# The end of a soft mixture of experts: three combine groups ahead of the last down-product, the rest by halves of the batches

### Which function is being tuned?

```python
def _L2_ffn_ref(x, ...):                 # 16 experts, 64 slots each
    x = _layernorm(x, norm_g, norm_b)
    se = _layernorm(slot_embeds, slot_g, slot_b) * scale
    logits = jnp.einsum('bnd,esd->bnes', x, se)
    dispatch = jax.nn.softmax(logits, axis=1)
    combine = jax.nn.softmax(logits.reshape(B, N, -1), axis=-1)
    slots = jnp.einsum('bnd,bnes->besd', x, dispatch)
    gate = jax.nn.gelu(jnp.einsum('besd,edf->besf', slots, Wg) + bg, approximate=False)
    up = jnp.einsum('besd,edf->besf', slots, Wu) + bu
    eout = jnp.einsum('besf,efo->beso', gate * up, Wd) + bd
    return jnp.einsum('bns,bso->bno', combine, eout.reshape(B, -1, 128))
...
x = x + _L2_ffn_ref(_layernorm(x), ...)
x = x + _L3_xattn_ref(_layernorm(x), ctx_1024, ctx_1024, ...)
```

### Which lines change?

The last odd logit sum (group 7) goes from GpSimd to VectorE. On TensorE the groups 0, 1 and 2 are combined for all batches between the last two down-products; the groups 3 to 7 follow the last one, first for batches 0 and 1, then for 2 and 3. VectorE takes each half's statistics right after that half's sums, and the attention's own pass over them falls away.

```diff
--- before.py
+++ after.py
@@ -91,7 +91,7 @@
     up_ps=4 * E1, dn_ps=4 * E1, acc=E1, done=1)
 per("m2", xpt=1, lt_ps=8, mx=8, ex=8, rz=8, ed=8, pd_ps=8, pd=8, sl_ps=8, sl_high=8, sl_low=8,
     gu_ps=2 * E2, gelu=2 * E2, ht=2 * E2, high=2 * E2 - LAST2, last=LAST2, low=2 * E2, dn_ps=8, es=8,
-    most=7, turn_ps=2, less=3, nmt=2, l_ps=1, even=4, odd=4, bd_ps=3, bd=3, gain=1, ctt=8, cm_ps=2, done=1)
+    most=7, turn_ps=2, less=3, nmt=2, l_ps=1, even=5, odd=3, bd_ps=3, bd=3, gain=1, ctt=8, cm_ps=2, done=2)
 per("m3", xx=1, xpt=3, xlo=1, ds_ps=1, top=7, up_ps=2 * E3,
     silu=2 * E3, sg=2 * E3, hm=2 * E3, high=2 * E3, low=2 * E3, dn_ps=2 * E3, acc=E3, stored=1)
 
@@ -539,7 +539,7 @@
                     share(k)
                 for n in range(2 * E2):
                     low(n)
-                    if n in (18, 21, 24, 27):
+                    if n in (18, 21, 24):
                         k = 1 + 2 * (n - 18) // 3
                         after("nmt", 2)
                         pool.tensor_tensor(CTT[:, k, :, :], CTT[:, k, :, :], NMB[:, :, :], ALU.add).then_inc(sem["m2_odd"], 1)
@@ -829,7 +829,7 @@
                         after("l_ps")
                         copy(NMB[:, :, :], bank4(LESS), "m2_nmt")
                 for k in range(8):
-                    after("odd" if k % 2 else "even", k // 2 + 1)
+                    after(*(("odd" if k % 2 else "even", k // 2 + 1) if k < 7 else ("even", 5)))
                     act.activation(CTT[:, k, :, :], CTT[:, k, :, :], ACT.Exp).then_inc(sem["m2_ctt"], 1)
 
             def m3():
@@ -1081,8 +1081,9 @@
                 def after(name, k=1):
                     dve.wait_ge(sem["at_" + name], v("at_" + name, k))
 
-                dve.wait_ge(sem[prev], 1)
-                stats(v, "at", 0, x)
+                if prev:
+                    dve.wait_ge(sem[prev], 1)
+                stats(v, "at", 0, x, begun=not prev)
                 if stage == "a2":
                     low_piece(last_pieces()[1])
                 norm(v, "at", 0, x)
@@ -1321,11 +1322,11 @@
                         after("less", 2)
                         dve.tensor_copy(HLF[:, :, 0], MXH)
                         dve.tensor_tensor(HLF[:, :, 1], MX4, MXH, ALU.subtract).then_inc(sem["m2_less"], 1)
-                    if j == 1 and 9 <= e < 13:
+                    if j == 1 and 9 <= e < 14:
                         if e == 9:
                             after("l_ps")
                             after("nmt", 2)
-                        k = 2 * (e - 9)
+                        k = 2 * (e - 9) if e < 13 else 7
                         dve.tensor_tensor(CTT[:, k, :, :], bank4(LESS), CTT[:, k, :, :], ALU.add).then_inc(sem["m2_even"], 1)
                     if j == 0 and e >= 6 and e % 2 == 0:
                         rows((e - 6) // 2)
@@ -1340,7 +1341,11 @@
                         at = (D + 1) * (b % 2)
                         last = dve.scalar_tensor_tensor(x[:, b, :], bank(2 + h, at, at + D), NR2[:, b:b + 1],
                                                         x[:, b, :], ALU.mult, ALU.add)
-                last.then_inc(sem["m2_done"], 1)
+                    last.then_inc(sem["m2_done"], 1)
+                    after("done", h + 1)
+                    for b in (2 * h, 2 * h + 1):
+                        last = dve.bn_stats(AST[:, b, :], x[:, b, :])
+                last.then_inc(sem["at_mv"], 1)
 
             def m3():
                 v = turn("m3")
@@ -1402,7 +1407,7 @@
             m1()
             attention("a2", "m1_done")
             m2()
-            attention("a3", "m2_done")
+            attention("a3", None)
             m3()
 
         @block.tensor
@@ -1931,18 +1936,26 @@
                     if n == 2 * 8:
                         after("nmt", 1)
                         mm(bank(LESS), ONB[:, :], NMT[0:2, 0:T], start=True, stop=True).then_inc(sem["m2_l_ps"], 1)
-                down(6)
-                down(7)
-                after("even", 4)
-                for k in range(8):
+                def combine(k, h):
+
                     after("es", k + 1)
                     after("ctt", k + 1)
-                    for b in range(NB):
+                    for b in (2 * h, 2 * h + 1):
                         at = (D + 1) * (b % 2)
-                        last = mm(bank(2 + b // 2, at, at + D + 1), CTT[:, k, b, :], ES[:, k, b, :],
+                        last = mm(bank(2 + h, at, at + D + 1), CTT[:, k, b, :], ES[:, k, b, :],
                                   start=(k == 0 and b % 2 == 0), stop=(k == 7 and b % 2 == 1))
-                        if k == 7 and b % 2 == 1:
-                            last.then_inc(sem["m2_cm_ps"], 1)
+                    return last
+
+                down(6)
+                after("even", 5)
+                for k in range(3):
+                    combine(k, 0)
+                    combine(k, 1)
+                down(7)
+                for h in range(2):
+                    for k in range(3, 8):
+                        last = combine(k, h)
+                    last.then_inc(sem["m2_cm_ps"], 1)
 
             def m3():
                 v = turn("m3")
```

### What did one profiled run look like?

The page is one execution under the profiler, slowest core; times in us unless marked ns, Lnnn a source line. Parts: engine busy times, 40 slices in busy tenths (PEclk is TensorE's granted clock), DMA queues, the critical chain, the costliest instruction groups (busy, mean ns, idle before and its releaser), DMA issues.

```text
span 335.3 us, 6803 instructions; the slowest of 8 cores (331.1 to 335.3 us)
## 1 busy us (share of the span) xinstructions
PE 280.1 (84%) x2685; PEld 198.6 (59%) x2685; DVE 217.0 (65%) x553; ACT 180.7 (54%) x377; POOL 126.9 (38%) x130
## 2 busy tenths in 40 slices
PE   1785598679999998988978789799798678899993
PEld 1652255336888885535665457688694467556662
DVE  3599854484777666455563765957705765668995
ACT  2230232725988883336733997666832579046551
POOL 3236194072000002025803540849902086225563
PEclk9998589999999999879858999999999955599999
DMA  7995000060156540000000000000000000000000
GB/s 154 294 325 204 1 0 1 2 231 21 27 226 244 202 183 0 2 0 2 3 3 0 0 0 2 3 2 2 3 2 0 2 2 3 2 0 1 2 2 31
DMA packets 3366, 18.30 MB, mean 55 GB/s; under 512 B 639, under 2 KB 895, under 8 KB 1799
## 3 DMA queue, kind: packets, MB, share of 16 engines
q1 hardware_dynamic: 3191, 17.63, 16.2%
q10 hardware_dynamic: 144, 0.25, 0.2%
HBM read 17.61 MB, written 0.26 MB: 53 GB/s over the span
## 4 chain that ended last, share of the span: by engine, by line
PE 56%; DVE 19%; ACT 11%; POOL 5%; issue 4%; DMA 3%; SPq 0%; DVEq 0%; ACTq 0%; POOLq 0%
PE PS L1811 9%; PE PS L1883 3%; ACT MA L761 3%; DMA ROW<-in_rows 3%; DVE MA L1116 2%; PE PS L1433 2%; PE PS L1959 2%; PE PS L1942 2%; PE PS L1804 2%; PE PS L1955 2%; PE PS L1956 2%; PE PS L1800 2%; PE PS L1801 2%; POOL MA L469 2%; PE PS L1437 2%
## 5 line engine op out<-in xcount | busy, mean ns | idle before, releaser
L403 POOL TENSOR_TENSOR ARS<-AVE,EXPO 128x4 f32<-128x4 f32 x8 | 8.5, 1062 | 78.1 <-DVE AVE L890 78.1
L499 POOL TENSOR_TENSOR MA<-MA 120x1024 f16<-120x1024 f32 x12 | 26.2, 2186 | 29.8 <-ACT MA L702 29.7
L1811 PEld LDWEIGHTS PS<-W,MA 128*128 128x128 f32 x256 | 33.0, 192 | 4.0
L1811 PE MATMUL PS<-W,MA 128*128 128x128 f32 x256 | 33.1, 275 | 0.0
L532 POOL TENSOR_TENSOR W<-W 128x256 f16<-128x256 f32 x32 | 23.2, 739 | 15.1 <-ACT W L795 15.0
L725 ACT ACTIVATE MA<-PS,B1P 128x512 f32<-128x512 f32 x32 | 21.9, 684 | 10.5 <-PE PS L1811 7.1
L1116 DVE TENSOR_REDUCE MA<-PS 128x4 f32<-128x480 f32 x32 | 19.5, 652 | 10.4 <-PE PS L1666 10.4
L565 ACT ACTIVATE ANT<-PS 128x256 f32<-128x256 f32 (+2 forms) x15 | 6.4, 426 | 34.1 <-PE PS L1623 17.0
L554 POOL TENSOR_TENSOR MA<-MA 128x512 f16<-128x512 f32 x16 | 18.5, 1158 | 16.4 <-ACT MA L847 16.4
L1433 PE MATMUL PS<-SELX 128*128 128x512 f16 x74 | 21.5, 427 | 1.3 <-ACT SET L652 1.3
L696 ACT ACTIVATE MA<-PS 120x1024 f32<-120x1024 f32 x16 | 16.4, 1024 | 7.5 <-PE PS L1700 7.2
(11 more groups left out here) (364 smaller groups left out, 862.9 us busy)
## 6 DMA issues: line engine op xcount, KB each, us to landing
AA<-in_split SPq DMA_DIRECT2D x9, 1024.0 KB, 4.6
W<-in_w SPq DMA_DIRECT2D x2, 2048.0 KB, 20.5
MA<-in_mid SPq DMA_DIRECT2D x1, 1216.0 KB, 12.5
SELX<-in_select SPq DMA_DIRECT2D x1, 512.0 KB, 18.0
ROW<-in_rows SPq DMA_DIRECT2D x1, 449.0 KB, 8.5
EAR<-in_early SPq DMA_DIRECT2D x1, 384.0 KB, 5.9
X<-in_x SPq DMA_DIRECT2D x1, 256.0 KB, 3.4
LAT<-in_late SPq DMA_DIRECT2D x1, 256.0 KB, 17.7
```

The source lines that it names most:

```text
L499: pool.tensor_tensor(ETL[u % 3][0:S2], ET[u % 2][0:S2], ETH[u % 3][0:S2], ALU.subtract).then_inc(sem["at_etl"], 1)
L1811: last = mm(bank((4, 0)[(e - 1) % 2], N * b, N * b + N), HID[:, c, N * b:N * b + N], W2[:, e - 1, c, :], start=(c == 0 and b == 0), stop=( ...
```

### What were the times without the change?

| what | before |
|---|---|
| time, median of 3 runs | 336.67 us (336.4 to 338.5) |
| the profiled execution's own time | 337.05 us |
| span of its slowest core (core 7) | 335.3 us (cores: 331.1 to 335.3) |
| mean granted TensorE clock of that core | 0.908 of full speed |
| TensorE / VectorE / ScalarE / GpSimd busy | 84% / 65% / 54% / 38% |

### What was predicted before the run?

The prediction took TensorE's path through about 15 us at the second mixture's end as decisive: 1.3 us from earlier combining plus 0.8 us behind it, 2.1 us less a little for a semaphore step, giving 334.7 us, range 332.9 to 336.6.

### What happened to the run time?

The edit hardly moved the run time (-0.46%).

| what | before | after |
|---|---|---|
| time, median of 20 runs each | 337.84 us | 335.94 us |
| ratio after to before | | 0.9954 (95% interval 0.9933 to 0.9975) |
| the profiled execution's own time, span of its slowest core | 337.05, 335.3 us | 335.93, 334.1 us |
| mean granted TensorE clock, slowest core | 0.908 | 0.903 |

The kernel is 0.46% faster, 1.55 us on 337.8; the interval reaches from 0.8 to 2.3 us. (The medians of the table are 1.90 us apart.) Some executions run several per cent longer at a lower clock, one of the twenty before among them (357.1 us); ratios and mean spans are taken from the others.

What follows compares the result with a forecast made beforehand.

Steps and rivals of the forecast that it cites:

- TensorE starts combining when the first exponential is there, gaining 1.3 us: End of second mixture: combining starts at 242.4, 0.53 us after the first exponential starts, and ends at 251.2 instead of 252.5.
- The moved sum and the early groups are two steps of one path, and together give the 1.3 us: Before the eighth down-product: GpSimd's subtractions end at about 242.5, three combine groups go first; combining ends 1.3 us earlier.
- The moved sum costs VectorE 0.68 us in slack, so nothing: Before VectorE's last products: the moved logit sum takes 0.68 us in slack of about that size, charged as nothing.
- The halves save 0.8 us behind the combine: From last combine to end of statistics: about 1.4 us instead of 2.2, as one half's work runs under TensorE's second half.
- The stretch at the lower clock moves along with the work: In the next attention, from slice 33 on: the lower-clock stretch was expected to move with the work; no cost given.
- The way to slower, the lower level during the combines: In the combines: TensorE, its idle gap filled, drops clock; some 5 us take 10, about 340 us; slower by over 1%: 0.05.

### Why was the prediction right in kind, and which steps failed?

The forecast was a gain of 2.1 us less a little, 334.7 us or 0.6%; measured were 335.94 us and, by the ratio, 0.46% with an interval of 0.25 to 0.67%. The main cause is the one forecast. Between the last two down-products TensorE stood idle for 2.2 us behind GpSimd; now it is back at work after 1.1 us, and the combine ends 0.96 us earlier. And VectorE does half of the final updates and statistics while TensorE combines the other half of the batches, which gives 0.66 us. Together the stretch from the start of the seventh down-product to the next attention's first transposition is 1.62 us shorter on every core (16.81 us before, 15.20 after).

Three steps of the forecast failed. Its largest term, 1.3 us for an earlier combine, was mis-sized and measured 0.96. It took the moved sum and the early groups for two steps of one path, where either alone ends the wait. And it had the stretch at the lower clock move along with the work at no cost; the pattern changed instead, and behind the changed stretch a core needed 0.27 us more on average in the profiled executions (78.36 us before, 78.63 after).

- *TensorE starts combining when the first exponential is there, gaining 1.3 us.* Right mechanism, mis-sized term: 0.96 us. The forecast took an exponential for 0.53 us, 4.27 over 8, which is about the spacing of eight pipelined ones; the first takes 0.63 us by itself and TensorE starts 0.14 us behind it, so it resumed 0.77 us after ScalarE began, not 0.53. And it summed the work to 8.7 us; with the down-product set between the passes it took 9.04 us, against 8.88 us before. The Trainium skill, "ScalarE: Activation LUTs", section "What ACT_TABLE_LOAD costs", states 186 ns plus 0.833 ns a column for an activation with immediate operands and an overlap of about 93 ns for neighbours; an estimate by it is 612 ns for 512 columns and 519 ns of spacing, and the trace agrees (612 ns in the median, 629 for the first, eight in 4.27 us).
- *The moved sum and the early groups are two steps of one path, and together give the 1.3 us.* This step failed: one of them is spare. The forecast itself had GpSimd done at about 242.5 and the first exponential at 242.4, and didn't see that each makes the other needless. With the sum moved alone TensorE resumed 2.60 us after the start of the seventh down-product, with the early groups and the sum left on GpSimd 2.63 us, with both 2.63 us, with neither 3.75 us. Taking the early groups out of the changed kernel even made the stretch 0.2 us shorter, 15.00 us against 15.20: TensorE resumes at nearly the same time and has no break in its passes.
- *The moved sum costs VectorE 0.68 us in slack, so nothing.* Right: with the sum on either engine the stretch takes 15.2 us, and the way to it, from the first down-product of the second mixture to the seventh, 27.1 us.
- *The halves save 0.8 us behind the combine.* Right mechanism, a little too large: 0.66 us, and 0.66 us come back when only the halves are taken out again. The end of the combine to the end of the statistics was 2.03 us before, not the 2.2 forecast, which counted from a combine ending at 252.5; it ended at 252.65. After, it is 1.37 us, as forecast.
- *The stretch at the lower clock moves along with the work.* Wrong. Before, it began 9.5 to 10.0 us after the attention's first transposition on all eight cores and lasted 27.3 us. After, it lasted 23.9 us in all, on six cores from 11.4 to 11.7 us on and on two in two pieces, the first from about 7.8 us on; and on four cores the clock fell again 73 us behind the transposition, so that the last 24 matmuls took 2.5 to 2.6 us instead of 1.6. From the transposition on those four cores need 78.97 to 79.07 us and the others 78.10 to 78.39. That the clock is what costs them the time is read from the records and not shown by a run.
- *The way to slower, the lower level during the combines.* It didn't happen: the granted clock is full in the slices of the combine, before and after.

The base was off too: the three runs known beforehand had a median of 336.67 us, twenty have 337.84. These 1.2 us are nearly the whole distance between the forecast 334.7 and the measured 335.94. That the two medians of twenty lie 1.90 us apart, close to the forecast gain, is luck: the stretch that was changed gives 1.62.

### What carries over to other kernels?

When a change does two things about one wait, work out for each alone when the waiting engine could go on; if the two times agree, one of them is spare, and the simpler order of work may be the better one. The start of a dependent engine is set by the first instruction's own duration and the signal behind it, not the mean spacing of a pipelined row of them. On eight cores whose arrival spreads over 5 us, judge a change of 1 us by an interval inside each core, and look at the slowest core only for what the change is worth.

### What did the runs show of the hardware?

On the slowest core of the kernel before, the lower level (0.50 of full speed, 1.2 of 2.4 GHz) held for 27.3 us, in which TensorE was busy for 23.16 by its records; ahead of it, at full clock, it was busy for 7.46 of 10.00 us. The Trainium skill, "TensorE: Matmul & The Clock Gate", section "What's actually happening", calls the lower level that of an idle or cold engine; by these records the engine was not idle, and the measurement decides. After a shift of 1.6 us ahead of it the pattern was another one, and not the same on all cores of one execution: 23.9 us in one piece on six cores, 3.4 and 20.5 us on two.

The exponential's table load took 1.28 us and the first exponential followed it at once (241.39 + 1.28 to 242.68). The Trainium skill, "ScalarE: Activation LUTs", section "What ACT_TABLE_LOAD costs", gives 1283 ns, which agrees, and 1380 ns of draining beside it, of which this trace shows nothing. That load and the first exponential are what TensorE's remaining 1.1 us of idle time waits for, when the early groups are there; without them GpSimd's subtractions end it at nearly the same time (2.60 us against 2.63 from the start of the seventh down-product).
